# Folding batch-norm weights one feed-forward pair later in a block kernel on one core

## The chip, the cores and the metric

The kernel runs on one core of one Trainium2 chip. Its engines are TensorE (PE in the profile; PEld is its weight load), VectorE (DVE), ScalarE (ACT), GpSimd (POOL) and SyncE (SP), which here only issues DMAs. The metric is the device time of one execution in microseconds (us), as a median over runs. A profile is one more execution; its times are read from that execution alone.

## The reference, cut to what matters

The input x is 4 x 1024 tokens of 128 values. Each token is normalised to `xn`, and two branches are added to x:

```
xn  = layernorm(x)                                  # per token
# attention branch
Wm  = W_attn + (A @ B).reshape(...)                 # 384 x 128
xa  = xn @ Wm.T                                     # q, k, v: 384 channels
xa  = (xa - mean(xa)) * rsqrt(var(xa) + eps) * bn_gamma + bn_beta   # over all tokens
y   = softmax(causal(q @ k.T / sqrt(128))) @ v
y   = (y @ W_proj.T) @ (W_proj + (pA @ pB)).T
# feed-forward branch
h   = gelu(xn @ sign_quantised(W_fc).T)             # 512 channels
h   = layernorm(h) * ln_w + ln_b                    # per token
out = x + y + h @ sign_quantised(W_pf).T
```

The batch norm is over all tokens of q, k and v, so it can be folded into weights once a 128 x 128 Gram matrix of `xn` is known: one 128 x 128 matrix M in place of the query and key weights, one matrix U in place of the value and output weights, and one bias row. The bias row also takes up `ln_b @ W_pf`.

## The kernel before, in words

The 4096 tokens are 32 tiles of 128. Each engine has its instructions in an order written out by hand, in one block of code for each engine; the engines meet at counting semaphores (`wait_ge` on one engine, `then_inc` on another), and a wait holds all that stands behind it on its engine.

The work goes in three stretches. First the input is loaded, normalised, transposed (`xT_hi`, `xT_lo`: f16 halves of each value), and the weights are prepared. Then come 16 feed-forward pairs k = 0 to 15, of two tiles each. Then come 19 attention units, with a causal row block or two in each. The list `STREAM` gives the order of pairs (`ffn`), query/value groups (`qu`) and units (`att`) that all engines follow; pair 11 is followed by `qu` 0, pair 12, `qu` 1 and so on.

A feed-forward pair passes through all engines:

- PE, `ffn_up` (L857, L858): four products into two banks, 512 columns each.
- ACT, `gelu` (L441) twice, then `g_high` (L449), a copy to f16.
- DVE, `f_stats` (L628, L632): mean and variance of each row of 512.
- POOL, `split_low` (L348): the low f16 part. One in four pairs, at k = 3, 7, 11 and 15, is followed by `inverse_std` (L355 to L357), which makes the factors `f_rs` of the last eight tiles with a power.
- SP: two transposing DMAs that bring both parts to `eT`.
- Five pairs later (`AHEAD` = 5), PE `ffn_down` (L908, L909, L913) and DVE `ffn_finish` (L640). `ffn_finish` of pair m waits for `f_rs` of m's group of four pairs: pairs 0 to 3 need the first `inverse_std`, pairs 4 to 7 the second. PE's `ffn_down` of pair m waits for `ffn_finish` of pair m - 2.

So in iteration k of `STREAM`, PE does `ffn_up` of pair k and `ffn_down` of pair k - 5, and DVE does `f_stats` of pair k and `ffn_finish` of pair k - 5.

Between the pairs stand the steps to the folded weights, a chain over four engines: POOL makes the batch-norm factors at k = 4 (L384 to L393); ACT scales two weights (`scaled_weights`, L496, L497); PE multiplies (`folded_weights`, L949 to L955); DVE takes maxima and spreads them on a diagonal (`weight_maxima`, L696 to L700); PE brings them to all rows (`maxima_across`, L961); DVE makes the scales (`weight_scales`, L706 to L717); ACT writes the high halves and the bias (`split_weights`, L502 to L506); DVE writes the low halves (`weights_low`, L722, L724). PE's first `qu` (L967) waits for the last of these.

Of the kernel before, what the change touches and what calls it, by code (L numbers as in the profile page):

```python
# [11 lines left out]
P = 128  # L12
# [3 lines left out]
GT = 4  # L16
# [61 lines left out]
def block_kernel(nc, x_d, w_d, lora_d, out_d):  # L78
    x_v = x_d.rearrange("b (n p) c -> p (b n) c", p=P)
    out_v = out_d.rearrange("b (n p) c -> p (b n) c", p=P)  # L80
    with ExitStack() as ctx:
# [3 lines left out]
        def sem(name):  # L85
# [27 lines left out]
        wq_fc = sb("wq_fc", [P, H], F16)  # L113
        wq_pf = sb("wq_pf", [P, HC, C], F16)
        wq_pf32 = sb("wq_pf32", [P, HC, C])
# [4 lines left out]
        ffn_scale = sb("ffn_scale", [P, 2])  # L120
        wm = sb("wm", [P, 3, C])
        wmT = sb("wmT", [P, 3 * C])
        woT = sb("woT", [P, C])
        two_proj = sb("two_proj", [P, C])
        gram = sb("gram", [P, C + 1])
# [9 lines left out]
        u_lo_w = sb("u_lo_w", [P, C], F16)  # L135
        bias4 = sb("bias4", [P, GT, C])
        w_ln = sb("w_ln", [P, HC, C])
# [5 lines left out]
        f_arg = sb("f_arg", [P, NT])  # L143
        f_r = sb("f_r", [P, NT])
        f_rs = sb("f_rs", [P, NT])
# [30 lines left out]
        prep_mm, prep_wm, two_mm, two_done = sem("prep_mm"), sem("prep_wm"), sem("two_mm"), sem("two_done")  # L176
        wm_done, pf32_done = sem("wm_done"), sem("pf32_done")
# [3 lines left out]
        h_done, gelu_done, fst_done, fmv_done, fr_done, ffin_done = (  # L181
            sem("h_done"), sem("gelu_done"), sem("fst_done"), sem("fmv_done"), sem("fr_done"), sem("ffin_done"))
        gram_cp, bn_z, bn_sums, bn_w, m_mm = (
# [114 lines left out]
        def _(pool):  # L298
# [52 lines left out]
            def inverse_std(half):  # L351

                at = slice(2 * GT * half, 2 * GT * (half + 1))
                pool.wait_ge(fmv_done, 2 * GT * (half + 1))
                seq.link(nc.gpsimd.tensor_scalar(f_arg[:, at], f_mv[:, at, 1], LN_EPS, None, ALU.add))  # L355
                seq.link(nc.gpsimd.tensor_tensor(f_r[:, at], f_arg[:, at], neg_half[:, 0:2 * GT], ALU.pow))
                nc.gpsimd.tensor_scalar(f_rs[:, at], f_r[:, at], ffn_scale[:, 0:1], None, ALU.mult).then_inc(fr_done, 1)  # L357

            def bias_add(g):

                pool.wait_ge(ffin_done, GT * (g + 1))
                pool.wait_ge(bias_done, GT + 2)
                nc.gpsimd.tensor_tensor(x_sb[:, bass.ds(GT * g, GT), :], x_sb[:, bass.ds(GT * g, GT), :], bias4[:],
                                        ALU.add).then_inc(badd_done, 1)

            for k in range(NK):
# [13 lines left out]
                if k == 4:  # L380

                    pool.wait_ge(w_in, 16)
                    pool.wait_ge(bn_sums, 4)
                    seq.link(nc.gpsimd.tensor_tensor(bn[:, 2, :], bn[:, 1, :], bn[:, 1, :], ALU.mult))  # L384
                    seq.link(nc.gpsimd.tensor_tensor(bn[:, 3, :], bn[:, 0, :], bn[:, 2, :], ALU.subtract))
                    seq.link(nc.gpsimd.tensor_scalar(bn[:, 4, :], bn[:, 3, :], 0.0, BN_EPS, ALU.max, ALU.add))
                    seq.mark(nc.gpsimd.tensor_tensor(bn[:, 5, :], bn[:, 4, :], neg_half[:, 0:3], ALU.pow))
                    seq.settle()
                    seq.link(nc.gpsimd.tensor_tensor(bn[:, 6, :], gamma_c, bn[:, 5, :], ALU.mult))
                    seq.link(nc.gpsimd.tensor_tensor(bn[:, 7, :], bn[:, 1, :], bn[:, 6, :], ALU.mult))  # L390
                    seq.link(nc.gpsimd.tensor_tensor(bn[:, 8, :], beta_c, bn[:, 7, :], ALU.subtract))
# [16 lines left out]
        def _(act):  # L408
# [42 lines left out]
            def combined_weights():  # L451

                act.wait_ge(two_mm, 1)
                nc.scalar.activation(wm[:].rearrange("p j c -> p (j c)"), banks[:, 4, 0:3 * C], ACT.Copy).then_inc(wm_done, 1)
                nc.scalar.activation(two_proj[:], banks[:, 4, 3 * C:4 * C], ACT.Copy).then_inc(two_done, 1)

# [42 lines left out]
            def split_weights():  # L499
# [3 lines left out]
                nc.scalar.activation(u_hi_w[:], banks[:, PREP_BANK, C + 1:2 * C + 1], ACT.Copy, scale=amax[:, 7:8]).then_inc(bias_done, 1)  # L503
                for t in range(GT):
                    nc.scalar.activation(bias4[:, t, :], banks[:, PREP_BANK, 257:257 + C], ACT.Copy).then_inc(bias_done, 1)
                nc.scalar.activation(u_hi[:, :, C:C + 1], xs_col[:].unsqueeze(2), ACT.Copy, scale=amax[:, 7:8]).then_inc(ucol_done, 1)  # L506

# [30 lines left out]
            for kind, k in STREAM:  # L538
# [35 lines left out]
        def _(dve):  # L574
# [38 lines left out]
            def lnw_scales():  # L613

                dve.wait_ge(lnw_all, 1)
                seq.link(nc.vector.tensor_reduce(lnw_abs[:, 1:2], banks[:, 2, 0:P], axis=AXX, op=ALU.max))
                seq.link(nc.vector.tensor_scalar(ffn_scale[:, 0:1], lnw_abs[:, 1:2], 1.0 / ZS, 1e-30, ALU.mult, ALU.max))
                seq.link(nc.vector.reciprocal(ffn_scale[:, 1:2], ffn_scale[:, 0:1]))
                for c in range(HC):
                    last = nc.vector.tensor_scalar(lnw_s[:, c:c + 1], lnw_c[:, c:c + 1], ffn_scale[:, 1:2], None, ALU.mult)  # L620
                last.then_inc(lnw_done, 1)

            def f_stats(m):
# [191 lines left out]
        def _(pe):  # L815
# [16 lines left out]
            def slot_free(kind, n):  # L832
# [110 lines left out]
            def folded_weights():  # L943
# [3 lines left out]
                pe.wait_ge(two_done, 1)  # L947
                pe.wait_ge(pf32_done, 1)
# [3 lines left out]
                mm(banks[:, PREP_BANK, C + 1:2 * C + 1], wv_scaled[:], two_proj[:], start=True, stop=True)  # L952
                mm(banks[:, PREP_BANK, 257:257 + C], bn[:, 8, 2:3].broadcast_to([P, P]), two_proj[:], start=True, stop=False)
# [145 lines left out]
```

## Time and profile before

| | |
|---|---|
| median of 3 runs | 137.53 us (137.29 to 137.64) |
| the profiled execution | 137.84 us |
| its span | 136.1 us |
| PE busy | 122.3 us, 90% of the span |
| DVE, ACT, POOL busy | 107.8, 111.2, 110.5 us |

The span is what the profile shows between the first and the last instruction; the execution's own time is 1.74 us longer. Busy time is a mean over stretches with different limits, so the rows further down are read stretch by stretch. In an instruction row the columns are start, duration (both in us from the span's start), engine, line, operation, output and inputs, count, and in brackets the engine's idle time ahead of it and what ended it. The durations of matmuls overlap, since they are pipelined: the step from one start to the next is the time that one takes from PE.

### The profile page before, as it was taken

The page shows a single profiled execution, that of the slowest core. Times are in us where ns is not written, and L with a number is a line of the kernel's source. Part 1 is how long each engine was busy: PE and PEld are TensorE (multiplying, and loading weights), DVE is VectorE, ACT ScalarE, POOL GpSimd, SP SyncE. Part 2 cuts the span into 40 slices and gives each one's busy share as a digit, 9 for nine tenths or more (in the row PEclk, how much of TensorE's full clock was granted, in tenths as well). Part 3 has the DMA queues.
Part 4 walks back from the last instruction along what each step waited for, and adds up shares of the span by engine and source line. Part 5 has one row for each costly group of instructions (what it writes and reads, how often), then busy time and mean ns, then how long its engine had stood idle before and what let it go on. Part 6 is the DMA issues. An engine that isn't in the chain of part 4 may idle for free.

```text
span 136.1 us, 3848 instructions
## 1 busy us (share of the span) xinstructions
PE 122.3 (90%) x1377; PEld 98.1 (72%) x1377; DVE 107.8 (79%) x368; ACT 111.2 (82%) x182; POOL 110.5 (81%) x106
## 2 busy tenths in 40 slices
PE   5979788999696899999999999999999999994980
PEld 5958666777476667777787877877688788783970
DVE  0799999999694779998994994995995987891652
ACT  4079899999977699999959989999799799995500
POOL 4387759999989999999999979969898859999300
PEclk9999999999999999999999999999999999999999
DMA  4998004299974899999999999999999999999725
GB/s 134 267 304 282 0 0 82 50 171 190 162 126 81 166 141 223 183 150 196 186 131 219 192 116 212 176 137 202 177 124 247 230 139 222 228 169 193 166 77 154
DMA packets 76418, 22.47 MB, mean 165 GB/s; under 512 B 67888, under 2 KB 76080, under 8 KB 76400
## 3 DMA queue, kind: packets, MB, share of 16 engines
q1 hardware_dynamic: 75504, 21.64, 90.1%
q10 hardware_dynamic: 896, 0.59, 1.5%
q8 instruction: 11, 0.18, 0.5%
q14 instruction: 7, 0.06, 0.1%
HBM read 3.35 MB, written 2.10 MB: 40 GB/s over the span
## 4 chain that ended last, share of the span: by engine, by line
PE 62%; POOL 11%; DVE 10%; DMA 6%; issue 5%; ACT 4%; SPq 0%; DVEq 0%; POOLq 0%; ACTq 0%
PE banks L1022 6%; PE banks L989 6%; PE banks L990 6%; PE banks L991 6%; PE banks L1013 6%; PE banks L1014 5%; PE banks L908 4%; PE banks L913 4%; PE banks L909 4%; POOL e_split L348 3%; DMA x_sb<-x_dram 3%; DVE ln_st L601 3%; DMA eT<-e_split 2%; PE banks L857 2%; PE banks L858 2%
## 5 line engine op out<-in xcount | busy, mean ns | idle before, releaser
L348 POOL TENSOR_TENSOR e_split<-e,e_split 128x1024 f16<-128x1024 f32 (+1 forms) x35 | 72.2, 2077 | 6.9 <-ACT e L527 6.7
L527 ACT ACTIVATE e_split<-banks,nbias,amax 128x1024 f16<-128x1024 f32 (+7 forms) x32 | 25.4, 843 | 5.8 <-DVE nbias L749 4.4
L745 DVE TENSOR_REDUCE nmax<-banks 128x1 f32<-128x1024 f32 (+7 forms) x32 | 22.9, 750 | 7.9 <-PE banks L992 7.9
L527 ACT ACTIVATE e<-banks,nbias,amax 128x1024 f32<-128x1024 f32 (+7 forms) x32 | 25.5, 851 | 0.0
L628 DVE BATCH_NORM_STATS2 fst<-e 128x6 f32<-128x512 f32 x32 | 20.4, 679 | 1.8 <-ACT e L441 1.8
L1013 PE MATMUL banks<-u_hi,eT 128*128 128x129 f16 x144 | 19.6, 220 | 1.9 <-DMA eT<-e_split 1.6
L1014 PE MATMUL banks<-u_lo,eT 128*128 128x128 f16 x144 | 19.6, 219 | 0.0
L441 ACT ACTIVATE e<-banks 128x512 f32<-128x512 f32 x32 | 17.3, 596 | 0.7 <-PE banks L858 0.7
L449 ACT ACTIVATE e_split<-e 128x1024 f16<-128x1024 f32 x16 | 17.0, 1061 | 0.4
L908 PE MATMUL banks<-w_hi,eT 128*128 128x128 f16 x112 | 15.5, 219 | 1.0 <-DVE x_sb L640 1.0
L1013 PEld LDWEIGHTS banks<-u_hi,eT 128*128 128x128 f16 x144 | 14.0, 98 | 3.1 <-issue 1.8
L990 PE MATMUL banks<-xT_lo,qT_hi 128*128 128x512 f16 (+3 forms) x48 | 15.6, 326 | 0.0
L989 PE MATMUL banks<-xT_hi,qT_hi 128*128 128x512 f16 (+3 forms) x48 | 15.6, 325 | 0.0
L909 PE MATMUL banks<-w_lo,eT 128*128 128x128 f16 x112 | 15.5, 219 | 0.0
L991 PE MATMUL banks<-xT_hi,qT_lo 128*128 128x512 f16 (+3 forms) x48 | 15.4, 326 | 0.0
L1014 PEld LDWEIGHTS banks<-u_lo,eT 128*128 128x128 f16 x144 | 14.1, 98 | 0.0
L1022 PE MATMUL banks<-u_hi,eT 128*128 128x129 f16 x144 | 13.4, 220 | 0.2 <-DMA eT<-e_split 0.2
L427 ACT ACTIVATE xn_ring<-x_sb,ln_nb,ln_r 128x128 f32<-128x128 f32 x21 | 9.0, 490 | 5.4 <-POOL ln_nb L320 5.3
L908 PEld LDWEIGHTS banks<-w_hi,eT 128*128 128x128 f16 x112 | 10.9, 98 | 3.0 <-DVE x_sb L640 2.0
L318 POOL TENSOR_TENSOR ln_r<-ln_arg,neg_half 128x4 f32<-128x4 f32 (+1 forms) x6 | 7.3, 1223 | 6.4 <-DVE ln_arg L608 4.9
L857 PE MATMUL banks<-wq_fc,xT_hi 128*128 128x512 f16 x32 | 12.2, 380 | 0.3 <-ACT e L441 0.3
L858 PE MATMUL banks<-wq_fc,xT_lo 128*128 128x512 f16 x32 | 12.1, 379 | 0.0
(164 smaller groups left out, 305.6 us busy)
## 6 DMA issues: line engine op xcount, KB each, us to landing
out_dram<-x_sb SPq DMA_DIRECT2D x6, 256.0 KB, 2.6
x_sb<-x_dram SPq DMA_DIRECT2D x4, 256.0 KB, 4.7
x_sb<-x_dram SPq DMA_DIRECT2D x2, 512.0 KB, 7.0
eT<-e_split SPq DMA_TRANSPOSE x64, 3.4
w_sb<-w_dram SPq DMA_DIRECT2D x1, 775.0 KB, 7.8
w_sb<-w_dram SPq DMA_DIRECT2D x1, 256.0 KB, 5.4
lora_sb<-lora_dram ACTq DMA_DIRECT2D x1, 192.0 KB, 4.4
out_dram<-x_sb ACTq DMA_DIRECT2D x1, 192.0 KB, 2.1
```

Of the source, the lines that this page charges most:

```text
L348: nc.gpsimd.tensor_tensor(e_split[:, buf, 1, 0:width(k)], e32[:, buf, 0:width(k)], e_split[:, buf, 0, 0:width(k)], ALU.subtract).then_inc( ...
L527: last = nc.scalar.activation(to[:, P * first:P * (first + i + 1)], scores_of(a, first, i + 1), ACT.Exp, bias=nbias[:, a % S_BUFS, s:s + 1 ...
L628: nc.vector.bn_stats(fst[:, n, :], e32[:, m % E_BUFS, H * t:H * (t + 1)]).then_inc(fst_done, 1)
L745: seq.mark(nc.vector.tensor_reduce(nmax[:, k % S_BUFS, s:s + 1], scores_of(k, first, i + 1), axis=AXX, op=ALU.max, negate=True))
L908: mm(to, eT[:, buf, 0, HC * t + c, :], w_hi[:, c, :], start=(c == 0), stop=False)
L909: mm(to, eT[:, buf, 0, HC * t + c, :], w_lo[:, c, :], start=False, stop=False)
L989: mm(to, qT_hi[:, query], xT_hi[:, keys], start=opens, stop=False, skip_group_check=True)
L990: mm(to, qT_hi[:, query], xT_lo[:, keys], start=False, stop=False, skip_group_check=True)
L991: mm(to, qT_lo[:, query], xT_hi[:, keys], start=False, stop=hi < end, skip_group_check=True)
L1013: mm(to, eT[:, buf, 0, first + j, :], u_hi[:, n, 0:SUM_COL], start=(j == 0), stop=False)
L1014: mm(to[:, 0:C], eT[:, buf, 0, first + j, :], u_lo[:, n, :], start=False, stop=False)
L1022: last = mm(to, eT[:, buf, 1, first + j, :], u_hi[:, n, 0:SUM_COL], start=False, stop=(j == i))
```

## The change

Five things are done.

- The steps to the folded weights stand one pair later on ACT, DVE and PE: `scaled_weights` ahead of pair 9 and not 8, `folded_weights` and `weight_maxima` at the end of iteration 9 and not 8, `maxima_across` and `weight_scales` in iteration 10 and not 9, `split_weights` in 11 and not 10. `weights_low` goes from 10 to 11. POOL's batch-norm factors stay at k = 4, and the first `qu` stays behind pair 11.
- DVE makes the power's argument, scaled so that the power is `f_rs` itself (`f_stats`, after every fourth pair). POOL's `inverse_std` is one instruction in place of three.
- `ln_b` is split into three bf16 pieces on POOL, between two blocks of the first norm. In `folded_weights` twelve bf16 products stand for four f32 ones, and ACT's f32 copy of the quantised weight (L552) goes.
- ACT copies the bias row once, not four times; POOL's `bias_add` reads the one row four times.
- ACT's two copies of the combined weights are one, and the column of `u_hi` is written by POOL after pair 15 and not by ACT in `split_weights`.

```diff
@@ inverse_std on POOL
-                pool.wait_ge(fmv_done, 2 * GT * (half + 1))
-                seq.link(nc.gpsimd.tensor_scalar(f_arg[:, at], f_mv[:, at, 1], LN_EPS, None, ALU.add))
-                seq.link(nc.gpsimd.tensor_tensor(f_r[:, at], f_arg[:, at], neg_half[:, 0:2 * GT], ALU.pow))
-                nc.gpsimd.tensor_scalar(f_rs[:, at], f_r[:, at], ffn_scale[:, 0:1], None, ALU.mult).then_inc(fr_done, 1)
+                pool.wait_ge(farg_done, half + 1)
+                nc.gpsimd.tensor_tensor(f_rs[:, at], f_arg[:, at], neg_half[:, 0:2 * GT], ALU.pow).then_inc(fr_done, 1)
@@ POOL, between ln_norm(4) and ln_norm(5)
+            pool.wait_ge(w_in, 16)
+            seq.link(nc.gpsimd.tensor_copy(lnb_part[:, 0, :], lnb_c))
+            seq.link(nc.gpsimd.tensor_tensor(lnb_rest[:], lnb_c, lnb_part[:, 0, :], ALU.subtract))
+            seq.link(nc.gpsimd.tensor_copy(lnb_part[:, 1, :], lnb_rest[:]))
+            nc.gpsimd.tensor_tensor(lnb_part[:, 2, :], lnb_rest[:], lnb_part[:, 1, :], ALU.subtract).then_inc(lnb_done, 1)
@@ POOL, in the loop over k
+                if k == NF - 1:
+                    pool.wait_ge(m_scale, 1)
+                    nc.gpsimd.tensor_scalar(u_hi[:, :, C:C + 1], xs_col[:].unsqueeze(2), amax[:, 7:8], None, ALU.mult).then_inc(ucol_done, 1)
@@ split_weights on ACT
-                for t in range(GT):
-                    nc.scalar.activation(bias4[:, t, :], banks[:, PREP_BANK, 257:257 + C], ACT.Copy).then_inc(bias_done, 1)
-                nc.scalar.activation(u_hi[:, :, C:C + 1], xs_col[:].unsqueeze(2), ACT.Copy, scale=amax[:, 7:8]).then_inc(ucol_done, 1)
+                nc.scalar.activation(bias_row[:], banks[:, PREP_BANK, 257:257 + C], ACT.Copy).then_inc(bias_done, 1)
@@ the loop over STREAM on ACT
-                    if k == 8:
+                    if k == 9:
                         scaled_weights()
-                    if k == 10:
+                    if k == 11:
                         split_weights()
                     ffn_front(k)
-                    if k == 5:
-                        act.wait_ge(wq_pf_done, 1)
-                        nc.scalar.activation(wq_pf32[:], wq_pf[:], ACT.Copy).then_inc(pf32_done, 1)
@@ f_stats on DVE
+                if m % 4 == 3:
+                    at = slice(2 * m - 6, 2 * m + 2)
+                    seq.settle()
+                    dve.wait_ge(fmv_done, 2 * m + 2)
+                    nc.vector.tensor_scalar(f_arg[:, at], f_mv[:, at, 1], LN_EPS, ffn_scale[:, 2:3],
+                                            ALU.add, ALU.mult).then_inc(farg_done, 1)
@@ the loop over STREAM on DVE
-                    if k == 9:
+                    if k == 10:
                         weight_scales()
-                    if k == 10:
+                    if k == 11:
                         weights_low()
                     f_stats(k)
                     back(k - AHEAD)
-                    if k == 8:
+                    if k == 9:
                         weight_maxima()
@@ folded_weights on PE
-                for c in range(HC):
-                    last = mm(banks[:, PREP_BANK, 257:257 + C], lnb_c[:, c:c + 1].broadcast_to([P, P]), wq_pf32[:, c, :], start=False, stop=(c == HC - 1))
+                for part in range(3):
+                    for c in range(HC):
+                        last = mm(banks[:, PREP_BANK, 257:257 + C], lnb_part[:, part, c:c + 1].broadcast_to([P, P]), wq_pf[:, c, :],
+                                  start=False, stop=(part == 2 and c == HC - 1))
@@ the loop over STREAM on PE
-                    if k == 9:
+                    if k == 10:
                         maxima_across()
@@ (between them: ffn_down of pair k - AHEAD)
-                    if k == 8:
+                    if k == 9:
                         folded_weights()
```

How the instructions stand is printed from the built programs, a row for each run of like instructions. On DVE before, from iteration 8: `f_stats` of pair 8, `ffn_finish` of pair 3, the maxima (L696 to L700), the scales, `f_stats` of pair 9, `ffn_finish` of pair 4.

```order
L628 BN_STATS fst<-e 128x6 x2
L632 BN_AGGR f_mv<-fst 128x2 x2
L640 SCALAR_TENSOR_TENSOR x_sb<-banks,f_rs,x_sb 128x128 x2
L696 TENSOR_REDUCE amax<-banks 128x1
L697 TENSOR_REDUCE amax<-banks 128x1
L700 TENSOR_SCALAR m_diag<-banks,amax 128x128 x2
L706 TENSOR_REDUCE amax<-banks 128x2
```

On DVE now, from the same place in iteration 8 (L631, L635 and L649 are `f_stats` and `ffn_finish`; L705 to L709 are the maxima, L715 the first of the scales):

```order
L631 BN_STATS fst<-e 128x6 x2
L635 BN_AGGR f_mv<-fst 128x2 x2
L649 SCALAR_TENSOR_TENSOR x_sb<-banks,f_rs,x_sb 128x128 x2
L631 BN_STATS fst<-e 128x6 x2
L635 BN_AGGR f_mv<-fst 128x2 x2
L649 SCALAR_TENSOR_TENSOR x_sb<-banks,f_rs,x_sb 128x128 x2
L705 TENSOR_REDUCE amax<-banks 128x1
L706 TENSOR_REDUCE amax<-banks 128x1
L709 TENSOR_SCALAR m_diag<-banks,amax 128x128 x2
L715 TENSOR_REDUCE amax<-banks 128x2
```

The maxima stood between `ffn_finish` of pairs 3 and 4; they stand now behind `ffn_finish` of pair 4.

On POOL before, at k = 3 and 4: `w_lo`, `inverse_std`, `split_low` of pair 4, the first batch-norm factor.

```order
L372 TENSOR_TENSOR w_lo<-w_centred,w_hi 128x512
L355 TENSOR_SCALAR f_arg<-f_mv 128x8
L356 TENSOR_TENSOR f_r<-f_arg,neg_half 128x8
L357 TENSOR_SCALAR f_rs<-f_r,ffn_scale 128x8
L348 TENSOR_TENSOR e_split<-e,e_split 128x1024
L384 TENSOR_TENSOR bn<-bn 128x3
```

On POOL now, at the same place:

```order
L376 TENSOR_TENSOR w_lo<-w_centred,w_hi 128x512
L360 TENSOR_TENSOR f_rs<-f_arg,neg_half 128x8
L353 TENSOR_TENSOR e_split<-e,e_split 128x1024
L388 TENSOR_TENSOR bn<-bn 128x3
L389 TENSOR_TENSOR bn<-bn 128x3
```

Two instructions of `inverse_std` are gone from POOL there, and likewise at k = 7, 11 and 15; what else POOL does in these pairs, and its order, stays.

## Rows read from the trace of the kernel before

**Rows 1.** Windows view: PE, PEld, DVE, ACT, POOL busy (count), granted clock, DMA.

```profile
47.00:122.00 75.00, 75.00 (x926) 58.78 (x924) 64.01 (x186) 69.21 (x105) 67.96 (x45) 1.00 1.12 181
```

**Rows 2.** Timeline of PE, 37 to 53 us, start rows of each step.

```profile
37.06 0.23 PE L908 MATMUL banks<-w_hi,eT 128*128 128x128 f16 x1 [1.03 <-DVE x_sb L640]
...
42.14 0.49 PE L949 MATMUL banks<-ident 128*128 128x128 f32 x2 [1.37 <-ACT wv_scaled L497]
...
43.36 1.06 PE L955 MATMUL banks<-wq_pf,w_sb 128*128 128x128 f32 x8
44.26 0.38 PE L857 MATMUL banks<-wq_fc,xT_hi 128*128 128x512 f16 x1
...
45.71 0.70 PE L961 MATMUL banks<-m_diag,ones 128*128 128x256 f32 x2 [0.43 <-DVE m_diag L700]
46.25 0.22 PE L908 MATMUL banks<-w_hi,eT 128*128 128x128 f16 x1
...
47.59 0.38 PE L857 MATMUL banks<-wq_fc,xT_hi 128*128 128x512 f16 x1
...
48.45 0.22 PE L908 MATMUL banks<-w_hi,eT 128*128 128x128 f16 x1
...
52.14 0.38 PE L967 MATMUL banks<-xT_hi,m_hi 128*128 128x512 f16 x1
```

**Rows 3.** Timeline of DVE, 42 to 52 us.

```profile
42.61 1.29 DVE L628 BATCH_NORM_STATS2 fst<-e 128x6 f32<-128x512 f32 x2 [1.77 <-ACT e L441]
...
44.03 0.59 DVE L640 SCALAR_TENSOR_TENSOR x_sb<-banks,f_rs,x_sb 128x128 f32<-128x128 f32 x2
44.53 0.28 DVE L696 TENSOR_REDUCE amax<-banks 128x1 f32<-128x129 f32 x1
...
46.45 0.42 DVE L706 TENSOR_REDUCE amax<-banks 128x2 f32<-128x256 f32 x1 [0.79 <-PE banks L961]
...
47.73 1.27 DVE L628 BATCH_NORM_STATS2 fst<-e 128x6 f32<-128x512 f32 x2
...
50.13 0.61 DVE L640 SCALAR_TENSOR_TENSOR x_sb<-banks,f_rs,x_sb 128x128 f32<-128x128 f32 x2 [0.91 <-POOL f_rs L357]
50.65 0.34 DVE L722 SCALAR_TENSOR_TENSOR m_lo<-banks,amax,m_hi 128x128 f16<-128x128 f32 x1
50.91 0.34 DVE L724 SCALAR_TENSOR_TENSOR u_lo_w<-banks,amax,u_hi_w 128x128 f16<-128x128 f32 x1
```

**Rows 4.** Timeline of POOL, 33 to 50 us.

```profile
33.85 0.26 POOL L355 TENSOR_SCALAR f_arg<-f_mv 128x8 f32<-128x8 f32 x1
34.20 1.67 POOL L356 TENSOR_TENSOR f_r<-f_arg,neg_half 128x8 f32<-128x8 f32 x1
...
36.24 2.13 POOL L348 TENSOR_TENSOR e_split<-e,e_split 128x1024 f16<-128x1024 f32 x1
...
41.32 6.31 POOL L348 TENSOR_TENSOR e_split<-e,e_split 128x1024 f16<-128x1024 f32 x3
47.59 0.27 POOL L355 TENSOR_SCALAR f_arg<-f_mv 128x8 f32<-128x8 f32 x1
...
49.71 0.32 POOL L357 TENSOR_SCALAR f_rs<-f_r,ffn_scale 128x8 f32<-128x8 f32 x1
```

**Rows 5.** Timeline of ACT, 47 to 49 us.

```profile
47.61 0.37 ACT L502 ACTIVATE m_hi<-banks,amax 128x128 f16<-128x128 f32 x1 [0.55 <-DVE amax L712]
...
48.12 0.78 ACT L505 ACTIVATE bias<-banks 128x128 f32<-128x128 f32 x4
```

**Rows 6.** Timeline of POOL, 19 us, where the four small operations come in.

```profile
19.30 1.64 POOL L318 TENSOR_TENSOR ln_r<-ln_arg,neg_half 128x8 f32<-128x8 f32 x1 [1.60 <-DVE ln_arg L608]
```

**Rows 7.** Timeline of PE, its first instruction group.

```profile
1.58 4.63 PE L862 MATMUL banks<-ident 128*128 128x128 f32 x20 [1.58 <-POOL ident L304]
```

**Rows 8.** Waits of PE after 46 us: in total, times, longest.

```profile
PE banks L1013 <- DMA eT<-e_split: 1.6, 1, 1.6
```

**Rows 9.** Timeline of SP's queue, from 43 us on.

```profile
43.47 58.86 SPq L279 DMA_TRANSPOSE eT<-e_split  x39
```

More of the change, by code:

```diff
@@ L113, in block_kernel @@
         wq_fc = sb("wq_fc", [P, H], F16)
-        wq_pf = sb("wq_pf", [P, HC, C], F16)
-        wq_pf32 = sb("wq_pf32", [P, HC, C])
+        wq_pf = sb("wq_pf", [P, HC, C], BF16)
+        lnb_part = sb("lnb_part", [P, 3, HC], BF16)
+        lnb_rest = sb("lnb_rest", [P, HC])
         lnw_abs = sb("lnw_abs", [P, 2])
@@ L119, in block_kernel @@
         lnw_s = sb("lnw_s", [P, HC])
-        ffn_scale = sb("ffn_scale", [P, 2])
-        wm = sb("wm", [P, 3, C])
+        ffn_scale = sb("ffn_scale", [P, 3])
+        combined = sb("combined", [P, 4, C])
+        wm, two_proj = combined[:, 0:3, :], combined[:, 3, :]
         wmT = sb("wmT", [P, 3 * C])
         woT = sb("woT", [P, C])
-        two_proj = sb("two_proj", [P, C])
         gram = sb("gram", [P, C + 1])
@@ L135, in block_kernel @@
         u_lo_w = sb("u_lo_w", [P, C], F16)
-        bias4 = sb("bias4", [P, GT, C])
+        bias_row = sb("bias_row", [P, C])
         w_ln = sb("w_ln", [P, HC, C])
@@ L143, in block_kernel @@
         f_arg = sb("f_arg", [P, NT])
-        f_r = sb("f_r", [P, NT])
         f_rs = sb("f_rs", [P, NT])
@@ L176, in block_kernel @@
         prep_mm, prep_wm, two_mm, two_done = sem("prep_mm"), sem("prep_wm"), sem("two_mm"), sem("two_done")
-        wm_done, pf32_done = sem("wm_done"), sem("pf32_done")
+        lnb_done = sem("lnb_done")
         lnw_spread, lnw_all, lnw_done = sem("lnw_spread"), sem("lnw_all"), sem("lnw_done")
@@ L180, in block_kernel @@
             sem("wln_done"), sem("wsum_done"), sem("wcentred_done"), sem("whi_done"), sem("wlo_done"))
-        h_done, gelu_done, fst_done, fmv_done, fr_done, ffin_done = (
-            sem("h_done"), sem("gelu_done"), sem("fst_done"), sem("fmv_done"), sem("fr_done"), sem("ffin_done"))
+        h_done, gelu_done, fst_done, fmv_done, farg_done, fr_done, ffin_done = (
+            sem("h_done"), sem("gelu_done"), sem("fst_done"), sem("fmv_done"), sem("farg_done"), sem("fr_done"), sem("ffin_done"))
         gram_cp, bn_z, bn_sums, bn_w, m_mm = (
@@ L353, in inverse_std @@
                 at = slice(2 * GT * half, 2 * GT * (half + 1))
-                pool.wait_ge(fmv_done, 2 * GT * (half + 1))
-                seq.link(nc.gpsimd.tensor_scalar(f_arg[:, at], f_mv[:, at, 1], LN_EPS, None, ALU.add))
-                seq.link(nc.gpsimd.tensor_tensor(f_r[:, at], f_arg[:, at], neg_half[:, 0:2 * GT], ALU.pow))
-                nc.gpsimd.tensor_scalar(f_rs[:, at], f_r[:, at], ffn_scale[:, 0:1], None, ALU.mult).then_inc(fr_done, 1)
+                pool.wait_ge(farg_done, half + 1)
+                nc.gpsimd.tensor_tensor(f_rs[:, at], f_arg[:, at], neg_half[:, 0:2 * GT], ALU.pow).then_inc(fr_done, 1)
             def bias_add(g):
                 pool.wait_ge(ffin_done, GT * (g + 1))
-                pool.wait_ge(bias_done, GT + 2)
-                nc.gpsimd.tensor_tensor(x_sb[:, bass.ds(GT * g, GT), :], x_sb[:, bass.ds(GT * g, GT), :], bias4[:],
+                pool.wait_ge(bias_done, 3)
+                nc.gpsimd.tensor_tensor(x_sb[:, bass.ds(GT * g, GT), :], x_sb[:, bass.ds(GT * g, GT), :],
+                                        bias_row[:].unsqueeze(1).broadcast_to([P, GT, C]),
                                         ALU.add).then_inc(badd_done, 1)
@@ L453, in combined_weights @@
                 act.wait_ge(two_mm, 1)
-                nc.scalar.activation(wm[:].rearrange("p j c -> p (j c)"), banks[:, 4, 0:3 * C], ACT.Copy).then_inc(wm_done, 1)
-                nc.scalar.activation(two_proj[:], banks[:, 4, 3 * C:4 * C], ACT.Copy).then_inc(two_done, 1)
+                nc.scalar.activation(combined[:].rearrange("p j c -> p (j c)"), banks[:, 4, :], ACT.Copy).then_inc(two_done, 1)
             ln_norm(0)
@@ L616, in lnw_scales @@
                 seq.link(nc.vector.tensor_reduce(lnw_abs[:, 1:2], banks[:, 2, 0:P], axis=AXX, op=ALU.max))
-                seq.link(nc.vector.tensor_scalar(ffn_scale[:, 0:1], lnw_abs[:, 1:2], 1.0 / ZS, 1e-30, ALU.mult, ALU.max))
+                seq.link(nc.vector.tensor_scalar(ffn_scale[:, 0:1], lnw_abs[:, 1:2], 1.0 / ZS, 1e-18, ALU.mult, ALU.max))
                 seq.link(nc.vector.reciprocal(ffn_scale[:, 1:2], ffn_scale[:, 0:1]))
+                seq.mark(nc.vector.tensor_scalar(ffn_scale[:, 2:3], ffn_scale[:, 1:2], ffn_scale[:, 1:2], None, ALU.mult))
                 for c in range(HC):
@@ L682, in norm_sums @@
                 dve.wait_ge(bn_z, 1)
-                dve.wait_ge(wm_done, 1)
+                dve.wait_ge(two_done, 1)
                 zb = banks[:, 4, 0:3 * (C + 1)].rearrange("p (j c) -> p j c", j=3)
@@ L719, in weights_low @@
             def weights_low():
-                dve.wait_ge(bias_done, GT + 2)
+                dve.wait_ge(bias_done, 3)
                 nc.vector.scalar_tensor_tensor(m_lo[:], m_ps[:, 0:C], amax[:, 6:7], m_hi[:], ALU.mult, ALU.subtract)\
@@ L843, in slot_free @@
                     pe.wait_ge(m_split, 3)
-                    pe.wait_ge(bias_done, GT + 2)
+                    pe.wait_ge(bias_done, 3)
             def ffn_up(*tiles):
@@ L947, in folded_weights @@
                 pe.wait_ge(two_done, 1)
-                pe.wait_ge(pf32_done, 1)
+                pe.wait_ge(lnb_done, 1)
+                pe.wait_ge(wq_pf_done, 1)
                 mm(banks[:, 4, 2 * P:3 * P], ident[:], ident[:], start=True, stop=True)
@@ L951, in folded_weights @@
                 mm(banks[:, PREP_BANK, C:C + 1], wm[:, 1, :], bn[:, 10, 0:1], start=True, stop=True)
-                mm(banks[:, PREP_BANK, C + 1:2 * C + 1], wv_scaled[:], two_proj[:], start=True, stop=True)
-                mm(banks[:, PREP_BANK, 257:257 + C], bn[:, 8, 2:3].broadcast_to([P, P]), two_proj[:], start=True, stop=False)
-                for c in range(HC):
-                    last = mm(banks[:, PREP_BANK, 257:257 + C], lnb_c[:, c:c + 1].broadcast_to([P, P]), wq_pf32[:, c, :], start=False, stop=(c == HC - 1))
+                mm(banks[:, PREP_BANK, C + 1:2 * C + 1], wv_scaled[:], two_proj, start=True, stop=True)
+                mm(banks[:, PREP_BANK, 257:257 + C], bn[:, 8, 2:3].broadcast_to([P, P]), two_proj, start=True, stop=False)
+                for part in range(3):
+                    for c in range(HC):
+                        last = mm(banks[:, PREP_BANK, 257:257 + C], lnb_part[:, part, c:c + 1].broadcast_to([P, P]), wq_pf[:, c, :],
+                                  start=False, stop=(part == 2 and c == HC - 1))
                 last.then_inc(m_mm, 1)
```

## The prediction

> **What bounds the kernel now.** I read the windows view first, then PE's timeline for its gaps, then the timelines of what ended each gap. From 47 to 122 us PE is busy for 75.00 of 75.00 us at a granted clock of 1.00 [rows 1]. So in that stretch nothing but PE's own work counts, and whatever moves PE's arrival at it moves the end. Ahead of it PE stands idle three times: 1.03 us at 37.06, ended by DVE's `ffn_finish` of pair 0; 1.37 us at 42.14, where `folded_weights` waits for ACT's scaled weights; and 0.43 us at 45.71, where `maxima_across` waits for DVE's diagonal [rows 2]. That is 2.83 us in all.
>
> The other thing to see is POOL. From 33.85 to 50 us its rows follow each other without an idle time in brackets [rows 4]. The second `f_rs` (L357 at 49.71, done at 50.03) is the end of that queue, and DVE shows it: `ffn_finish` of pair 4 starts at 50.13 after 0.91 us of idle, released by `f_rs` [rows 3]. It is the first user of the second group of factors.
>
> Last, how near the end of the weight chain is to PE's need: the last low half (L724) is done at 50.91 + 0.34 = 51.25, and PE's first `qu` starts at 52.14 [rows 2, 3]. The slack is 0.89 us.
>
> **The steps that move.** On DVE the maxima stood between `ffn_finish` of pair 3 (44.03) and pair 4 (50.13), and they started at 44.53 [rows 3]. They now stand behind `ffn_finish` of pair 4, which needs the second `f_rs`. That is a new wait in front of the maxima, and PE's `maxima_across` is behind it, with everything PE has left queued behind that.
>
> When does the second `f_rs` come? In POOL's queue the three instructions take 36.24 - 33.85 = 2.39 us up to the next split, and the power alone takes 1.67 (I take 1.65 from start to start): 0.74 us less each time [rows 4]. The batch-norm factors and the splits stay. So the second group starts at 47.59 - 0.74 = 46.85 and ends at 46.85 + 1.67 = 48.52. DVE starts 0.10 us behind `f_rs`, as it did (50.03 to 50.13), at 48.62. DVE was free by about 45, since ACT's pair 9 is held by POOL's split of pair 5 (one f32 tile is freed only then, at 41.32 - 0.74 + 2.1 = 42.7), so DVE waits nearly 4 us.
>
> From there every step goes by the distances of the trace [rows 2, 3]:
> - `ffn_finish` to maxima 44.53 - 44.03 = 0.50: maxima at 49.12.
> - Maxima to PE's `maxima_across` 45.71 - 44.53 = 1.18: PE at 50.30 (45.71 before).
> - PE to DVE's scales 46.45 - 45.71 = 0.74: 51.04. Scales to `f_stats` 47.73 - 46.45 = 1.28: 52.32.
> - `f_stats` to `ffn_finish` 44.03 - 42.61 = 1.42: 53.74. Its factor is there; its bank is, too: PE's `ffn_down` of pair 5 ends at 50.30 + 0.54 + 1.34 = 52.18.
> - `ffn_finish` to the low halves 0.50: 54.24; the low halves 0.26 + 0.34: 54.84. `qu` 0 on PE: 54.88.
> - ACT's high halves lie beside this: scales to L502 is 47.61 - 46.45 = 1.16, so 52.20, then 0.51 for two copies and at most 0.78 for the bias [rows 5]; done by 53.5, ahead of 54.24.
>
> PE by itself would be at `qu` 0 at 50.30 + 0.54 (L961) + 1.34 (`ffn_down`, 46.25 to 47.59) + 0.86 (`ffn_up`, 47.59 to 48.45) + 1.34 = 54.38 [rows 2], so it also waits 0.50 us for the low halves. `qu` 0 starts at 54.88 and not at 52.14: **2.74 us later**. From there PE has no gap to give up, so the end moves by the same.
>
> **What the change saves on PE, and why it comes to nothing.** The first `f_rs` is 0.74 us earlier, so the gap at 37.06 shrinks by about that. `folded_weights`, one pair later, finds ACT ready: the 1.37 us go. The four f32 products take 44.26 - 43.36 = 0.90 us; twelve one-pass products of 128 columns go at the 0.056 us step of `ffn_down` (24 of them in 1.34 us) and take 0.67: 0.23 less [rows 2]. PE is through `ffn_up` of pair 10 at about 37.06 - 0.74 + 1.35 + 2 x 2.20 (two pairs) + 1.89 (folding) + 0.86 = 44.8. All of this lies ahead of the stop at `maxima_across`, which ends at 50.30: PE waits about 5.5 us there, and only makes that wait longer. It is worth 0 at the end as long as POOL sets 48.52.
>
> **The small edits.** POOL's four operations on `ln_b` come where POOL idles 1.60 us [rows 6]; four links of 0.2 to 0.35 us are 0.8 to 1.4, so 0, and at worst +0.2 if the idle falls short. The f32 copy, three bias copies and the column leave ACT (about 1.3 us); ACT bounds nothing before 50 us and then waits for the scales: 0. DVE's two extra tiny operations fall where it waits: 0. POOL's 0.74 us after pairs 11 and 15 only let it run further ahead: 0. `bias_add` reads one row four times: 0, bounds -0.1 to +0.3, since its instruction form has the same size. Together -0.3 to +0.5 around the sum.
>
> **The sum.** Profiled execution 137.84 + 2.74 = 140.6 us, span 138.8. The profiled execution lies 0.31 us above the median, so against 137.53 the forecast is 140.3 us, own range 139.7 to 141.0.
>
> **A clock that falls.** PE's first ten f32 products of 128 columns take 4.63 us, some 0.45 each [rows 7]; the four at 43.36 take 0.225 each [rows 2], though the clock column reads 1.00 in all windows. So after standing idle before the launch PE ran at its lower level (1.2 GHz and not 2.4) for at least 4.6 us. Inside the kernel the longest idle is 1.4 us, and no fall follows. The new one is about 5.5 us. If the level falls in it, the rows give the price: 4.6 us of work at half speed costs 2.3 us, less the 0.50 us of waiting at `qu` 0 that it fills: +1.8, 142.1 us. The Trainium skill, "TensorE: Matmul & The Clock Gate", section "HAM oscillation — how this bites in real kernels", warns that idle gaps of PE between bursts throw it back to the lower clock; by that rule this rival is the case to expect. No gap in this trace is long enough to show it.
>
> **The rivals.**
> - *PE's clock falls in the new gap*: 142.1, range 141.0 to 142.8. For: rows 7, and a gap four times the longest before. Against: nothing within the kernel shows it, and it may strike only some executions. 30%.
> - *The end is not PE's alone*: SP's queue issues 39 transposes in 58.86 us, 1.51 each, almost without pause [rows 9], and PE waits 1.6 us for one near the end [rows 8]. If that landing kept its time, PE's delay would eat this wait first: +2.74 - 1.6 = +1.1, 138.7. For: SP has little slack. Against: the waited part is of a unit whose scores PE itself makes a few us before, so it moves along. 12%.
> - *Faster*: the second `f_rs` isn't what holds the maxima. It decides at DVE's arrival at `ffn_finish` of pair 4, near 45: with `f_rs` there, PE keeps its gains of about 0.74 + 1.37 + 0.23, but `ffn_down` of pair 6 still needs that `ffn_finish`, and it can come no more than 50.13 - 48.62 = 1.5 us earlier: 136.0. It would need POOL 3.5 us faster than its rows. 5%.
> - *No change*: that the new wait and the gains cancel has no mechanism here but a mix of the above. 3%.
>
> The forecast has 50%. The range to hold 8 in 10 is 139.2 to 142.6: it takes in the clock's rival and its own range, and leaves out 138.7 and below. Within 0.3%, or 0.4 us, is what a measurement can't tell from no change. Faster: 0.05. Same: 0.03. Slower: 0.92.
>
> **What would show it.** In the changed kernel's DVE timeline: `ffn_finish` of pair 4 with some 3.8 us idle ahead of it, released by POOL's `f_rs`, near 48.6, and the maxima right behind. In PE's: no gap at the folding, one of about 5.5 us ahead of `maxima_across`, near 50.3; 0.5 us ahead of `qu` 0, released by DVE's low halves, near 54.9; then none until the last units. POOL: one row of 1.67 us where there were three. Matmuls of 128 columns behind the long gap that step by 0.11 us and not 0.056 would show the fallen clock. The forecast is wrong if DVE has no wait at pair 4, if POOL's second power ends well before 48, or if PE has gaps after `qu` 0 that absorb the shift.

## The result: 4% slower, and the profile after

| | before | changed |
|---|---|---|
| median of 5 runs | 137.49 us (137.12 to 137.64) | 143.17 us (142.35 to 145.61) |
| profiled execution | 137.84 us | 142.97 us |
| its span | 136.1 us | 141.0 us |
| mean granted clock | 1.00 | 0.964 |

The ratio is 1.039 (95% interval 1.035 to 1.044). Every ratio here leaves out the executions in a slower state that any kernel falls into now and then (here the one at 145.61 us), so it differs a little from the quotient of the medians, 1.041. The forecast was 140.3 us with a range up to 142.6 us; the time lies above both.

The page of the changed kernel shows the place at a glance. These are the busy tenths of PE and DVE in 40 equal slices, and the granted clock:

```profile
PE   5869798899799079999999999999999999996990
DVE  0799999999996159899999598596895996893652
PEclk9968999999999955999999999999999999999999
```

PE has one nearly empty slice, the 14th (45.8 to 49.4 us), and in the two slices behind it the clock is at five tenths. PE's timeline around it (start, duration, engine, line, operation, count, idle ahead and what ended it), which answers to [rows 2]:

```profile
42.77 0.44 PE L959 MATMUL banks<-ident 128*128 128x128 f32 x2
...
43.95 0.84 PE L966 MATMUL banks<-wq_pf,lnb_part 128*128 128x128 bf16 x12
44.62 0.38 PE L866 MATMUL banks<-wq_fc,xT_hi 128*128 128x512 f16 x1
...
50.34 1.22 PE L973 MATMUL banks<-m_diag,ones 128*128 128x256 f32 x2 [4.68 <-DVE m_diag L709]
...
53.91 0.63 PE L866 MATMUL banks<-wq_fc,xT_hi 128*128 128x512 f16 x1
54.34 0.63 PE L867 MATMUL banks<-wq_fc,xT_lo 128*128 128x512 f16 x1
...
57.08 0.38 PE L979 MATMUL banks<-xT_hi,m_hi 128*128 128x512 f16 x1
```

The folding (L959) has no idle time ahead of it any more. `maxima_across` (L973) has 4.68 us, ended by DVE's diagonal. Behind it products of 512 columns step by 0.43 us (53.91 to 54.34) where they stepped by 0.22 (44.62 and on). The first `qu` (L979) starts at 57.08, against 52.14 before.

DVE's timeline gives the reason; it answers to [rows 3]:

```profile
43.47 1.28 DVE L631 BATCH_NORM_STATS2 fst<-e 128x6 f32<-128x512 f32 x2 [0.42 <-ACT e L449]
44.67 0.30 DVE L635 BATCH_NORM_AGGREGATE f_mv<-fst 128x2 f32<-128x6 f32 x2
48.63 0.61 DVE L649 SCALAR_TENSOR_TENSOR x_sb<-banks,f_rs,x_sb 128x128 f32<-128x128 f32 x2 [3.66 <-POOL f_rs L360]
49.16 0.28 DVE L705 TENSOR_REDUCE amax<-banks 128x1 f32<-128x129 f32 x1
...
51.60 0.42 DVE L715 TENSOR_REDUCE amax<-banks 128x2 f32<-128x256 f32 x1 [1.31 <-PE banks L973]
...
54.78 0.34 DVE L731 SCALAR_TENSOR_TENSOR m_lo<-banks,amax,m_hi 128x128 f16<-128x128 f32 x1
```

DVE had nothing to do from 45.0 on but to wait for POOL's `f_rs`, with the maxima right behind. POOL's own timeline, to be set beside [rows 4]:

```profile
40.63 6.31 POOL L353 TENSOR_TENSOR e_split<-e,e_split 128x1024 f16<-128x1024 f32 x3
46.90 1.63 POOL L360 TENSOR_TENSOR f_rs<-f_arg,neg_half 128x8 f32<-128x8 f32 x1
48.50 4.20 POOL L353 TENSOR_TENSOR e_split<-e,e_split 128x1024 f16<-128x1024 f32 x2
```

One instruction of 1.63 us stands where there were three, and it ends at 48.5.

The windows view of the changed kernel, with columns as in [rows 1] (the clock is the third number from the end):

```profile
46.00:48.00 2.00, 0.00 (x0) 0.00 (x0) 0.00 (x0) 0.82 (x2) 2.00 (x2) 1.00 1.02 192
48.00:50.00 2.00, 0.00 (x0) 0.00 (x0) 1.33 (x6) 0.58 (x1) 2.00 (x2) 0.76 0.98 190
50.00:52.00 2.00, 1.66 (x9) 1.30 (x10) 0.69 (x3) 0.00 (x0) 2.00 (x2) 0.50 1.20 147
52.00:54.00 2.00, 2.00 (x21) 2.00 (x20) 1.90 (x10) 0.79 (x3) 2.00 (x5) 0.50 1.08 239
54.00:56.00 2.00, 2.00 (x11) 0.90 (x9) 1.68 (x8) 0.73 (x2) 1.53 (x1) 0.53 1.10 98
56.00:58.00 2.00, 2.00 (x31) 1.65 (x29) 1.80 (x7) 1.59 (x3) 0.31 (x1) 1.00 1.09 219
```

The clock fell to its lower level while PE stood idle, near 49, and came back just before 56, after some 5.5 us of work at half speed. (The page's third and fourth slices show another, shorter low stretch, from near 8 to near 11.5 us, behind an idle of 1.74 us where PE has little to do. The traces of four kernels below have it too, also ones without a stop, and it moves nothing that can be seen: PE's steps at 29 and 37 us stand within 0.2 us of before.)

Where the 4.9 us of span went is read by setting the starts of the same steps in both traces side by side: `qu` 0 is 4.94 us late, and so are `qu` 1 to 4 (to within 0.01). Between `qu` 4 and the third attention unit another 0.49 us is lost, and then 5.42 us stay to 126 us. The wait for a transpose near the end is shorter than before (1.1 us against 1.6, [rows 8]), so the last part starts 4.89 us late. What lies outside the span grew by 0.23 us.

The 0.49 us are one short gap on PE. Views of the changed kernel's DVE, ACT, PE and POOL around it:

```profile
72.08 2.04 DVE L640 TENSOR_SCALAR f_arg<-f_mv,ffn_scale 128x8 f32<-128x8 f32 x1
...
74.56 1.21 DVE L754 TENSOR_REDUCE nmax<-banks 128x1 f32<-128x1024 f32 x1
...
76.05 1.20 ACT L532 ACTIVATE e_split<-banks,nbias,amax 128x1024 f16<-128x1024 f32 x1 [2.71 <-DVE nbias L758]
...
78.40 0.39 PE L1001 MATMUL banks<-xT_hi,qT_hi 128*128 128x512 f16 x1 [0.31 <-ACT e L532]
...
71.97 2.13 POOL L353 TENSOR_TENSOR e_split<-e,e_split 128x1024 f16<-128x1024 f32 x1 [1.39 <-ACT e_split L457]
```

DVE's new power argument, eight values in each partition, takes 2.04 us; in two of its three other places it takes 0.23. It starts 0.11 us behind a POOL split and ends at 74.12, with it (71.97 + 2.13 = 74.10). The row maximum behind it is late, so the first exponentials are, so a bank is freed late. The same thing happens to the first power argument (31.78, 1.11 us, beside a split that ends at 32.86). This fits the Trainium skill, "SBUF — State Buffer", section "SBUF: two separate sides": some VectorE operations and GpSimd's take turns at a shared port pair, each for its whole instruction. The trace agrees in both places, as far as the ends show it: each time the split had started first. No run here separates the port from another cause that would couple the two engines.

### The profile page after: what moved, and what is told of

Read it like the earlier page. It is cut to its first block, busy times and chain, and to the rows that moved or that the text cites. A ratio compares the mean times of both kernels' runs of the same rounds, so it can differ in the third digit from the quotient of the medians.

```text
span 141.0 us, 3856 instructions
## 1 busy us (share of the span) xinstructions
PE 124.8 (89%) x1381; PEld 100.2 (71%) x1381; DVE 111.6 (79%) x373; ACT 110.2 (78%) x176; POOL 109.3 (78%) x103
## 4 chain that ended last, share of the span: by engine, by line
PE 56%; DVE 10%; ACT 9%; issue 9%; POOL 9%; DMA 5%; DVEq 0%; POOLq 0%; ACTq 0%
PE banks L1025 5%; PE banks L1034 5%; PE banks L1001 5%; PE banks L1002 5%; PE banks L1003 5%; PE banks L1026 5%; ACT e L449 4%; PE banks L917 3%; PE banks L918 3%; PE banks L922 3%; POOL e_split L353 3%; DMA eT<-e_split 3%; DVE ln_st L603 3%; DMA x_sb<-x_dram 2%; PE banks L867 2%
## 5 line engine op out<-in xcount | busy, mean ns | idle before, releaser
L631 DVE BATCH_NORM_STATS2 fst<-e 128x6 f32<-128x512 f32 x32 | 20.5, 681 | 0.8 <-ACT e L449 0.7
L917 PE MATMUL banks<-w_hi,eT 128*128 128x128 f16 x112 | 16.4, 227 | 0.9 <-DVE x_sb L649 0.9
L918 PE MATMUL banks<-w_lo,eT 128*128 128x128 f16 x112 | 16.4, 226 | 0.0
L917 PEld LDWEIGHTS banks<-w_hi,eT 128*128 128x128 f16 x112 | 11.5, 103 | 2.8 <-DVE x_sb L649 1.6
L866 PE MATMUL banks<-wq_fc,xT_hi 128*128 128x512 f16 x32 | 12.7, 396 | 0.3 <-ACT e L449 0.3
L867 PE MATMUL banks<-wq_fc,xT_lo 128*128 128x512 f16 x32 | 12.6, 395 | 0.0
L649 DVE SCALAR_TENSOR_TENSOR x_sb<-banks,f_rs,x_sb 128x128 f32<-128x128 f32 x32 | 9.5, 340 | 3.7 <-POOL f_rs L360 3.7
```

Of the source, the lines that this page charges most:

```text
L631: nc.vector.bn_stats(fst[:, n, :], e32[:, m % E_BUFS, H * t:H * (t + 1)]).then_inc(fst_done, 1)
L917: mm(to, eT[:, buf, 0, HC * t + c, :], w_hi[:, c, :], start=(c == 0), stop=False)
L918: mm(to, eT[:, buf, 0, HC * t + c, :], w_lo[:, c, :], start=False, stop=False)
```

## The experiments

Each kernel ran beside the kernel before on one chip; that kernel's median was 137.69 us beside the first four and 137.50 us beside the last three. The theory: the moved maxima wait behind `ffn_finish` of pair 4 for POOL's second power; this stop is 2.7 us, the clock that falls in it 2.2, DVE's argument 0.5. The rivals: the other edits cost, not the late steps; the late steps cost by themselves whatever POOL does; and the clock costs nothing.

**Late steps alone (e1_late_only).** The kernel before, with only these edits, and on ACT `scaled_weights` at 9 for 8 and `split_weights` at 11 for 10:

```diff
-                    if k == 9:
+                    if k == 10:
                         weight_scales()
-                    if k == 10:
+                    if k == 11:
                         weights_low()
...
-                    if k == 8:
+                    if k == 9:
                         weight_maxima()
...
-                    if k == 9:
+                    if k == 10:
                         maxima_across()
...
-                    if k == 8:
+                    if k == 9:
                         folded_weights()
```

> The kernel before with the one-pair-later steps alone. Theory (the maxima are held by ffn_finish of pair 4, which waits for POOL's second power): the power ends at 50.0 as before, so ffn_finish of pair 4 starts near 50.1, maxima_across near 51.9, the idle ahead of it is over 6 us, the clock falls, and the time is about 144 us (143 to 146), slower than the full change. Rival (the other edits of the change are what costs): at most 138 us.

Measured: 143.49 us (143.32 to 145.68), ratio 1.043 (1.037 to 1.048), inside the expected range. DVE and then PE:

```profile
50.28 0.61 DVE L640 SCALAR_TENSOR_TENSOR x_sb<-banks,f_rs,x_sb 128x128 f32<-128x128 f32 x2 [4.45 <-POOL f_rs L357]
...
51.98 1.22 PE L961 MATMUL banks<-m_diag,ones 128*128 128x256 f32 x2 [5.92 <-DVE m_diag L700]
```

With POOL's power in its old form the stop is longer, and the move alone makes the kernel as slow as the whole change. That the other edits cost the 5 us is out. Against the whole change this kernel's `qu` 0 is 0.89 us later (57.97), but it has no gap at the third unit.

**Everything else, steps early (e2_rest_only).** The same edits taken back in the changed kernel, all others kept.

> The changed kernel with the steps put back one pair earlier, all other edits kept. Theory: no long idle, clock 1.00, PE's gap at the folding 0.7 us smaller and ffn_finish of pair 4 at 48.6, against 0.5 us lost where VectorE's power argument stands beside a POOL split: 136.0 to 137.3 us. Rival (the other edits cost): 140 us or more.

Measured: 137.35 us (136.87 to 139.46), ratio 0.998 (0.995 to 1.002): no change that can be told, and just above the 137.3 of the theory. In its trace `qu` 0 starts at 51.38, 0.76 us earlier than before, and PE has the same gap as the changed kernel, at 72.70:

```profile
72.70 0.39 PE L1001 MATMUL banks<-xT_hi,qT_hi 128*128 128x512 f16 x1 [0.32 <-ACT e L532]
```

From there it is 0.28 us ahead. So the other edits gain 0.76 us and lose 0.49 again.

**POOL's power two splits earlier (e3_power_early).** The changed kernel with

```diff
-                if k < NF and k % 4 == 3:
+                if k in (3, 5, 11, 15):
                     inverse_std(k // 4)
```

> The changed kernel with POOL's second power after the split of pair 5 and not of pair 7; the steps stay late. Theory: the power ends near 44.4, ffn_finish of pair 4 starts near 45, maxima_across near 46.6, no fall of the clock, about 137 us (136.2 to 138.2). Rival (the late steps cost by themselves, whatever POOL does): 141 us or more.

Measured: 139.13 us (138.41 to 139.32), ratio 1.011 (1.005 to 1.016). The power starts at 42.66 and ends at 44.3, `ffn_finish` of pair 4 starts at 44.83, and `maxima_across` comes at 46.52 with no long idle and no fall of the clock there. This shows that POOL's power held them: 4 us of the loss go by one moved instruction. But the time is 0.9 us above the expected range. The reason is in its waits (engine, line, waited for: total, times, longest):

```profile
ACT e_split L457 <- DMA eT<-e_split: 2.1, 1, 2.1
PEld banks L922 <- DMA eT<-e_split: 1.8, 1, 1.8
```

The splits of pairs 6 and 7 are 1.65 us later, and PE stands idle for 1.67 us, until 51.53, for the transposed low part of pair 6. What I had left out is who waits for the splits that the power was put ahead of. There is another sign of POOL and DVE in each other's way, a DVE operation on one value per partition that takes 0.19 us in the changed kernel, and here 2.16:

```profile
48.41 2.16 DVE L726 TENSOR_TENSOR amax<-m_bias,amax 128x1 f32<-128x1 f32 x1
```

It holds up the low halves behind it, for which PE waits another 0.47 us; `qu` 0 comes at 53.08.

**PE kept busy (e4_keep_busy).** The changed kernel with 21 products without use in the stop:

```diff
                     if k == 10:
+                        pe.wait_ge(gelu_done, 20)
+                        for _ in range(21):
+                            mm(banks[:, 3, :], xT_hi[:, tokens(0)], wq_fc[:], start=True, stop=True)
                         maxima_across()
```

> The changed kernel with 21 idle products of 512 columns (4.5 us, result unused, in a bank that the next pair overwrites) on PE ahead of maxima_across, which it would else spend idle. The stop stays as long. Theory (2.2 us of the loss are the clock's fall): clock 1.00 behind the stop, qu 0 near 54.9, 140.9 us (140.4 to 141.4). Rival (the clock costs nothing, the stop all): 143 us as it is.

Measured: 141.23 us (141.09 to 141.92), ratio 1.028 (1.023 to 1.033), inside the expected range and 1.9 us faster than the changed kernel though PE does 4.5 us more. (The two ran at different times; by their ratios to the kernel before, 1.039 and 1.028, it is 1.6 us.) Its PE timeline:

```profile
45.62 4.70 PE L1059 MATMUL banks<-wq_fc,xT_hi 128*128 128x512 f16 x21
50.48 0.70 PE L973 MATMUL banks<-m_diag,ones 128*128 128x256 f32 x2 [0.16 <-DVE m_diag L709]
...
55.36 0.39 PE L979 MATMUL banks<-xT_hi,m_hi 128*128 128x512 f16 x1 [0.64 <-DVE u_lo_w L733]
```

and its window behind the stop:

```profile
50.00:56.00 6.00, 5.20 (x59) 3.76 (x58) 5.11 (x20) 2.83 (x6) 6.00 (x7) 1.00 1.08 190
```

The clock stays at 1.00, `maxima_across` takes its old 0.70 us, and `qu` 0 comes at 55.36, after a wait of 0.64 us for the low halves. This separates the two parts. Against 52.14, the stop alone costs 3.22 us; the clock costs the rest to 57.08, 1.72 us. The stop is 0.48 us more than in the sum ahead: 0.18 are in `maxima_across` (50.48 for 50.30), and 0.30 are in one DVE operation behind it, which takes 0.19 us in the changed kernel and here

```profile
52.37 0.49 DVE L726 TENSOR_TENSOR amax<-m_bias,amax 128x1 f32<-128x1 f32 x1
```

until 52.86, as two POOL splits end at 52.84. These 0.30 us are this kernel's own; without them the clock's part in the changed kernel is 2.0 us. The rival that the clock costs nothing is out.

**Maxima ahead of the finish (e5_maxima_first).** The changed kernel, POOL untouched:

```diff
                     f_stats(k)
-                    back(k - AHEAD)
                     if k == 9:
                         weight_maxima()
+                    back(k - AHEAD)
```

> The changed kernel with VectorE's maxima ahead of ffn_finish of pair 4; all else as changed, POOL too. Theory (only the place behind that ffn_finish holds them): maxima near 45, maxima_across near 46.2, no idle over 3 us and no fall of the clock; the scales stay behind ffn_finish of pair 4 (near 49.1), so PE waits some 2 us for the low halves and qu 0 comes near 53: 138.4 us (137.8 to 139.2). Rival (the step is held by something else that is late, ACT or the folding): 141 us or more.

Measured: 139.02 us (138.78 to 139.35), ratio 1.011 (1.009 to 1.013), inside the expected range. The maxima start at 44.92, and PE's timeline has

```profile
46.08 0.70 PE L973 MATMUL banks<-m_diag,ones 128*128 128x256 f32 x2 [0.40 <-DVE m_diag L709]
...
53.16 0.39 PE L979 MATMUL banks<-xT_hi,m_hi 128*128 128x512 f16 x1 [2.32 <-DVE u_lo_w L733]
```

The 2.32 us of idle for the low halves were expected (some 2 us), and the clock stays at 1.00 through them. One call in another place on one engine takes back 4.2 us. Where POOL's power is late as ever, the place of the maxima behind it is what cost.

**The argument on ScalarE (e6_rest_arg_act).** The kernel of the second experiment (steps early), with DVE's `tensor_scalar` replaced by the instruction below. It stands in four places of ACT's order, the fourth ahead of the first exponentials, and DVE makes its bias once.

```diff
+                nc.scalar.activation(f_arg[:, at], f_mv[:, at, 1], ACT.Identity, bias=ffn_scale[:, 3:4],
+                                     scale=ffn_scale[:, 2:3]).then_inc(farg_done, 1)
```

> The kernel of the second run (steps early, other edits kept) with the power's argument made by ScalarE in place of VectorE. Theory (a VectorE tensor_scalar of eight f32 values that starts beside a POOL split waits until the split ends): the two long ones of 1.1 and 2.0 us are gone, PE has no 0.5 us gap at the third attention unit, its gap at 37 us shrinks by up to 0.7 us but the folding's grows by as much, so 0.5 us faster than that kernel: 136.8 us. Rival (the long ones are harmless): 137.3 us as it was.

Measured: 137.36 us (136.25 to 139.18), ratio 0.997 (0.994 to 0.999). In the trace each of the four arguments takes 0.38 us, the first of them here:

```profile
33.33 0.38 ACT L541 ACTIVATE f_arg<-f_mv,ffn_scale 128x8 f32<-128x8 f32 x1
```

PE's gap at the third attention unit is gone, and the unit stands 0.66 us ahead of before and not 0.28. PE's first gap, ahead of `ffn_down` of pair 0, is gone too, but the one at the folding grows from 0.72 to 1.37 us, as expected, and `qu` 0 is no earlier (51.48 against 51.38). So the trace shows that the argument's place on DVE made the gap at the third unit. The time does not show it: 136.8 us was expected, the medians of the two kernels agree as the rival had it, and this one's runs spread over 2.9 us.

**Scales ahead too (e7_scales_ahead).** The changed kernel with the argument on ScalarE, and on DVE

```diff
-                    if k == 10:
-                        weight_scales()
-                    if k == 11:
+                    if k == 10:
                         weights_low()
                     f_stats(k)
-                    back(k - AHEAD)
                     if k == 9:
                         weight_maxima()
+                        weight_scales()
+                    back(k - AHEAD)
```

> The changed kernel (folding late) with VectorE's maxima and scales ahead of ffn_finish of pair 4, the low halves ahead of f_stats of pair 10, and the power's argument on ScalarE. Theory: maxima_across near 46.2, scales done near 48.2, ffn_finish of pair 4 at 48.7 as POOL allows, low halves near 50, qu 0 near 50.6 and not 52.14, no other loss: 136.0 us (135.6 to 136.6), faster than both. Rival (POOL's or SyncE's queue then sets the end): 137.3 us or more.

Measured: 136.73 us (135.74 to 138.34), ratio 0.992 (0.989 to 0.995): 6.4 us faster than the changed kernel, but only 0.8% faster than the kernel before, by four of its six runs; the other two lie above that kernel's median. The median is just above the expected range. `qu` 0 comes at 51.32, 0.82 us ahead of before; the forecast was 50.6. PE lost 0.56 us at the folding (for ACT), 0.60 at `maxima_across`, 0.51 at `ffn_down` of pair 6 and 0.47 within it (for its transposed low part). And in the profiled execution, which at 138.23 us was the second longest of the six, the lead is gone at the end. Its PE timeline there:

```profile
121.48 0.22 PE L1032 MATMUL banks<-u_hi,eT 128*128 128x129 f16 x1 [1.01 <-DMA eT<-e_split]
124.57 0.22 PE L1032 MATMUL banks<-u_hi,eT 128*128 128x129 f16 x1 [1.56 <-DMA eT<-e_split]
```

Before there was one such wait, at 124.3; here there are two. POOL is still ahead there (its last `bias_add` at 118.25 for 119.09), but SyncE's queue is behind: the output copy that stood at 115.34 stands at 116.10. So in this execution SyncE's transposes, which the prediction had as a rival for hiding a delay, take back what PE gains. Why the queue is behind stays open, and so does whether the shorter executions keep more of the lead.

## Why the prediction was wrong

**What held, step by step.** The direction, and the mechanism with its place: the new wait ahead of the maxima. `ffn_finish` of pair 4 was put at 48.62 and came at 48.63; the maxima at 49.12 and 49.16; `maxima_across` at 50.30 and 50.34; the stop at about 5.5 us and it was 4.7, since PE's first gap had not closed. The folding lost its gap, and that brought nothing. PE had no gap between `qu` 0 and the attention. Two of the signs named did not come: PE had no 0.5 us of idle ahead of `qu` 0, since slow products filled it, as the clock's rival had it, and there was a gap behind `qu` 0, the 0.31 us of idle at 78.40.

**The step that failed: the clock.** The forecast's sum, 137.84 + 2.74, has no term for it, on the ground that no fall follows the idle times inside the kernel before. "PE's clock falls in the new gap" stood as a rival with 30%, behind the forecast. It is what happened, and it cost 1.7 to 2.2 us. All five runs of the changed kernel show a mean clock between 0.952 and 0.974; the four of the kernel with PE kept busy, from 0.984 to 1.00. So it isn't an accident of some. Both the warning of the Trainium skill ("TensorE: Matmul & The Clock Gate", section "HAM oscillation — how this bites in real kernels") and [rows 7] pointed to it, and the trace agrees with that warning: granted 1.00 up to 48 us, 0.50 from 50 us. I gave the absence of a fall in a trace without long gaps more weight than it had. (The longest idle there was not 1.4 us, either, but the 1.6 us of [rows 8].) A trace in which PE never stands still for over 1.7 us says nothing about one in which it stands still for nearly 5.

**The term that was mis-sized.** The rival's price, +1.8 us, was 4.6 us of work at half speed less the wait it fills. In the trace PE worked some 5.5 us at half speed, and the `maxima_across` product itself, on the path of the scales, took 1.22 us and not 0.70, so the scales began 1.26 us behind it and not 0.74. In times the fall costs 1.9 us (143.17 against 141.23), in the traces 1.7 to 2.0 at `qu` 0. In the changed kernel's trace 57.08 - 54.88 = 2.20 us at `qu` 0 are beyond the stop of the sum, against 1.8: the size was nearly right. What puts the profiled execution, 142.97, beyond even this rival (142.4 against its own 137.84) are these 0.4 us, the 0.5 of the edit below, and the 0.2 us outside the span, less some 0.5 at the end. The median, 143.17, lies 1.1 us above the rival's 142.1: the other 0.5 us come from taking the profiled execution as 0.31 us longer than the median, as before, where it was 0.20 us shorter.

**The edit costed at nothing.** "DVE's two extra tiny operations fall where it waits: 0." The power's argument comes four times, and the fourth does not fall there: it stands ahead of the first row maximum, at the start of the attention, and it took 2.04 us beside a POOL split: 0.49 us on PE's path. The first took 1.11 us and ate the 0.74 us by which `f_rs` should have moved `ffn_finish` of pair 0: PE's first gap stayed (0.88 us, against 1.03). That had no price, here because the stop came behind it, and with the steps early because PE would then have waited longer for ACT at the folding (51.48 for `qu` 0 against 51.38).

**What POOL's saving is worth.** It was put at 0 as long as the stop lasts, and held. Without the stop, the early steps with all other edits have `qu` 0 0.76 us ahead.

## What to carry to other kernels

Ahead of moving a step later in an engine's order, list every wait that it is moved past and when each is released: here one `ffn_finish`, waiting for another engine's queue, turned a move meant to fill 1.4 us into a stop of 4.7. A stop of some microseconds on TensorE is priced with the half-speed work behind it, and a tiny VectorE operation in the attention's path is priced by the longest GpSimd instruction that may run beside it. The better repair was to put the step ahead of the wait, and the scales with it, and not to hurry the engine that was waited for, since that queue had others behind it.

## What the runs showed of the hardware

- TensorE's clock fell in an idle of 4.7 us (and of 5.9 with the late steps alone) and came back after about 5.5 us of dense work; with an idle of 2.3 us in the same stretch (maxima first) it stayed at 1.00. The length of the idle is not all: near 8 us, where PE's work is sparse, the clock fell in the five traces with 1.25 to 1.82 us of idle there (changed kernel, late steps alone, PE kept busy, maxima first, argument on ScalarE), and not in the four with 0.56 to 0.97 us. With the stop filled by products without use the clock stayed at 1.00 and the kernel gained 1.6 to 1.9 us.
- A VectorE operation on eight f32 values took 0.23 us alone and 1.11 and 2.04 us beside a GpSimd `tensor_tensor`, ending with it each time; one on a single value took 0.19, 0.49 and 2.16 us in three kernels (changed, PE kept busy, power early), the long ones up to the end of a split. The same argument on ScalarE took 0.38 us in all four places.
